# Attention steps in one uniform order, with the output products as four column tiles

**Profile.** One profiled execution on the slowest core, in us unless ns is written; L12 is line 12 of the kernel. 1 busy time (PEld: TensorE's weight loads), 2 busy tenths in 40 slices (PEclk: granted clock), 3 DMA queues, 4 the chain that ended last, 5 costly groups with the idle time before them and its releaser, 6 DMA issues.

```text
span 1452.2 us, 21685 instructions; the slowest of 8 cores (1438.4 to 1452.2 us)
## 1 busy us (share of the span) xinstructions
PE 1347.6 (93%) x7216; PEld 533.5 (37%) x7216; DVE 968.6 (67%) x893; ACT 703.2 (48%) x977; POOL 181.3 (12%) x100
## 2 busy tenths in 40 slices
PE   7888988998999589999999999999999999999999
PEld 3344444444444334423333333333323323232343
DVE  2666647657656444678888686867787988878600
ACT  1233433333333333556666656565666666656400
POOL 0000000000000112312323030220401203030000
PEclk9989999999999799999999999999999999999999
DMA  8636656456553762421332213040403003010120
GB/s 279 195 121 198 182 146 223 160 158 229 165 161 101 241 230 81 152 84 59 115 116 102 72 68 131 8 160 8 160 9 136 32 26 135 9 37 8 37 87 29
DMA packets 83851, 168.78 MB, mean 116 GB/s; under 512 B 5152, under 2 KB 54560, under 8 KB 79136
## 3 DMA queue, kind: packets, MB, share of 16 engines
q1 hardware_dynamic: 83744, 167.40, 34.4%
HBM read 123.34 MB, written 44.04 MB: 115 GB/s over the span
## 4 chain that ended last, share of the span: by engine, by line
PE 72%; DVE 7%; DMA 6%; issue 5%; ACT 4%; SPq 3%; POOL 2%; DVEq 0%; ACTq 0%; POOLq 0%
PE psB L461 28%; PE psB L462 21%; PE psA L462 13%; PE psA L461 9%; DMA arena<-xo 4%; POOL arena L1076 2%; ACT arena L834 2%; ACT arena L805 1%; DMA s_v<-arena 1%; SPq L311 1%; DVE arena L882 1%; DVE arena L867 1%; DMA s_q<-arena 1%; DVE arena L916 1%; DVE arena L868 1%
## 5 line engine op out<-in xcount | busy, mean ns | idle before, releaser
L999 DVE TENSOR_TENSOR arena<-arena 128x2048 f32<-128x2048 f32 (+7 forms) x292 | 603.3, 2066 | 97.6 <-ACT arena L834 58.7
L461 PE MATMUL psB<-arena 128*128 128x512 f32 (+1 forms) x1088 | 512.4, 612 | 14.1 <-DMA arena<-wkv 7.0
L462 PE MATMUL psB<-arena 128*32 128x512 f32 (+9 forms) x3456 | 456.6, 535 | 18.5 <-POOL arena L1076 15.1
L834 ACT ACTIVATE arena<-psA 128x1024 f32<-128x1024 f32 x344 | 341.9, 1021 | 197.1 <-PE psA L462 101.5
L462 PE MATMUL psA<-arena 32*128 32x512 f32 (+7 forms) x1792 | 322.8, 565 | 13.7 <-DMA arena<-s_v 11.2
L461 PEld LDWEIGHTS psB<-arena 128*128 128x128 f32 x1088 | 198.5, 195 | 287.2 <-issue 285.9
L461 PE MATMUL psA<-arena 128*128 128x512 f32 x496 | 234.7, 628 | 44.7 <-DVE arena L910 21.4
L1076 POOL TENSOR_TENSOR arena<-arena 128x512 f32<-128x512 f32 (+1 forms) x80 | 130.5, 1636 | 1132.1 <-ACT arena L834 1114.1
L462 PEld LDWEIGHTS psB<-arena 128*32 128x32 f32 (+1 forms) x3456 | 138.2, 128 | 265.4 <-issue 255.2
L834 ACT ACTIVATE arena<-psB 128x1024 f32<-128x1024 f32 x168 | 171.6, 1021 | 97.2 <-PE psA L462 93.2
L462 PEld LDWEIGHTS psA<-arena 32*128 32x128 f32 (+1 forms) x1792 | 111.9, 181 | 162.0 <-issue 157.2
(11 more groups left out here) (69 smaller groups left out, 530.3 us busy)
## 6 DMA issues: line engine op xcount, KB each, us to landing
arena<-xt SPq DMA_DIRECT2D x8, 2048.0 KB, 12.0
arena<-xr SPq DMA_DIRECT2D x32, 512.0 KB, 6.5
arena<-xo SPq DMA_DIRECT2D x32, 512.0 KB, 6.3
s_v<-arena SPq DMA_DIRECT2D x32, 256.0 KB, 5.0
s_k<-arena SPq DMA_DIRECT2D x32, 256.0 KB, 3.2
s_x<-arena SPq DMA_DIRECT2D x16, 512.0 KB, 4.0
arena<-s_x SPq DMA_DIRECT2D x16, 512.0 KB, 5.6
out<-arena SPq DMA_DIRECT2D x32, 256.0 KB, 2.4
```

Source lines behind the costliest of these rows:

```text
L461: return e.matmul(out, w, x, start=start, stop=stop)
L462: return e.matmul(out, w, x, start=start, stop=stop, skip_group_check=True, tile_position=tp)
L834: e.activation(A(o, 1024), bank3(2 * (k % 3), 0, [[1, 1024]]), AF.Exp).then_inc(a_e, 1)
L999: t = e.tensor_tensor(a3, a3, A3(src + ec, [[512, 4], [1, w]]), OP.add)
```

**Timings so far.**

- time, median of 3 runs: 1483.58 us (1463.26 to 1506.56)
- profiled execution, its own time: 1453.73 us
- its span (slowest core): 1452.2 us; the 8 cores 1438.4 to 1452.2 us
- granted TensorE clock of the cores, mean: 0.970 to 0.981
- TensorE matmul (PE) busy: 1347.6 us, 93%
- VectorE (DVE) busy: 968.6 us, 67%
- ScalarE (ACT) busy: 703.2 us, 48%
- GpSimd (POOL) busy: 181.3 us, 12%
- chain that ended last: PE 72%, DVE 7%, DMA 6%, issue 5%, ACT 4%
- 1040 to 1400 us: PE / ACT / DVE busy: 354.68 / 216.32 / 278.81 us of 360

**Computes.**

```python
xn = _layernorm(x, axis=-1)                       # x: 4 x 4096 x 1024, f32
x = x + attn(xn) + ffn(xn)

# attn: 16 heads, latent of 128
q = rms_norm((xn @ Wq).reshape(b, t, 16, 64)...)
kv = xn @ Wkv
k = rms_norm((kv @ Wk).reshape(b, t, 16, 32)...)
v_c = (kv @ Wv).reshape(b, t, 16, 32)...
scores = einsum(q[..., :32], k) / 8, causal
out = pad(softmax(scores) @ v_c, 32) @ Wo
# ffn: block-quantised to 6 bits (blocks of 32, values on a grid), then
out = xd @ wd.T + bias
```

**Patch.** The blocks of two steps are gone. Each step issues its scores, then the denominators where a quad is due, then the V products of the step before, then its share of unit products. The denominators of a quad stand two steps behind its last. The unit products of a group are spread evenly over its steps from the fourth on (in group 0 from the fifth on), and each is issued as four column tiles of 32 output rows, side by side on the array, in place of one full product. Queues of the other engines follow the new order. The edits of SyncE's queue and some unchanged lines are left out below.

```diff
-    nb = len(steps) // 2
     quad_of = [4 * s[0] + s[1] for s in steps]
-    av_in, den_in = [[] for _ in range(nb)], [None] * nb
-    nxt, closed, waiting = 0, 0, None
-    for b in range(nb):
-        if waiting is not None:
-            den_in[b] = waiting
-            closed, waiting = waiting + 1, None
-        while nxt <= 2 * b and quad_of[nxt] <= closed:
-            av_in[b].append(nxt)
-            if nxt == last[quad_of[nxt]]:
-                waiting = quad_of[nxt]
-                nxt += 1
-                break
-            nxt += 1
-    return steps, first, last, quad_of, av_in, den_in, list(range(nxt, len(steps)))
-
-
-STEPS, FIRST, LAST, QUAD, AV_IN, DEN_IN, AV_TAIL = _plan()
+    return steps, first, last, quad_of
+
+
+STEPS, FIRST, LAST, QUAD = _plan()
 NS = len(STEPS)
-NB = NS // 2
-G_BLOCK = [FIRST[4 * g] // 2 for g in range(4)] + [NB]
-UNIT_RUNS = {1: [2, 1, 1], 2: [3, 3, 2, 2, 2], 3: [2, 2, 2, 2, 2, 1, 1]}
+G_STEP = [FIRST[4 * g] for g in range(4)] + [NS]
+
+DEN_AT = {LAST[q] + 2: q for q in range(15)}
 
 
 def _runs():
 
-    runs = [None] * NB
-    for g in (1, 2, 3):
-        b = G_BLOCK[g] + 1
-        for k in range(8):
-            lo = 8 if g == 1 else 0
-            for n in UNIT_RUNS[g]:
-                runs[b] = (8 * (g - 1) + k, lo, lo + n)
-                lo += n
-                b += 1
+
+    runs = [None] * NS
+    for g in range(4):
+        steps = range(F_FROM if g == 0 else G_STEP[g] + 3, G_STEP[g + 1])
+        first, end = {0: (0, 8), 1: (8, 12)}.get(g, (0, 12))
+        total, done, unit, k = 8 * (end - first), 0, 8 * (g - 1), first
+        for i, s in enumerate(steps):
+            want = total if s == steps[-1] else -(-total * (i + 1) // len(steps))
+            n = min(want - done, end - k)
+            if n > 0:
+                runs[s] = (unit, k, k + n)
+                done, k = done + n, k + n
+                if k == end:
+                    unit, k = unit + 1, first
+        assert done == total, (g, done, total)
     return runs
 
 
+F_FROM = 4
 RUNS = _runs()
-F_BLOCK = {2 + f: f for f in range(8)}
-UNIT_END = {r[0]: b for b, r in enumerate(RUNS) if r and r[2] == 12}
 
 
 def _pairs():
 
-    pair, den, free, e = [], [None] * 16, [], 0
-    for b in range(NB):
-        for half in range(2):
-            if half == 1 and DEN_IN[b] is not None:
-                den[DEN_IN[b]] = len(free)
-                free.append(("ln", DEN_IN[b] + 1))
-            pair.append(len(free))
-            free += [("exp", e + 1), ("exp", e + 2)]
-            e += 2
+    pair, den, free = [], [None] * 16, []
+    for s in range(NS):
+        pair.append(len(free))
+        free += [("exp", 2 * s + 1), ("exp", 2 * s + 2)]
+        if s in DEN_AT:
+            den[DEN_AT[s]] = len(free)
+            free.append(("ln", DEN_AT[s] + 1))
...
@@ -634,12 +622,13 @@
                     if f:
                         e.wait_ge(v_f, f)
                 for k in range(lo, hi):
-                    m = mm(bank(7), A(f_act(t) + 128 * k, 128), A(W + 6144 * half + 512 * k, 512),
-                           k == 0, k == 7)
+                    for c in range(4):
+                        m = mm(bank(7, 0, 512, 32 * c, 32), A(f_act(t) + 128 * k + 32 * c, 32),
+                               A(W + 6144 * half + 512 * k, 512), k == 0, k == 7, tp=(0, 32 * c))
                 if hi == 8:
                     m.then_inc(p_f, 1)
 
-            def unit(u, lo, hi, bk=7):
+            def unit(u, lo, hi, bk=7, tiled=False):
                 j, half = unit_tile(u)
                 if u == 0 and lo == 8:
                     e.wait_ge(w_ld, 32)
@@ -647,11 +636,17 @@
                     e.wait_ge(af_ld[j % 2], 16 * ((j - 4) // 2 + 1))
                 for k in range(lo, hi):
                     if k < 8:
-                        lhs = A(AF_ + 1024 * (j % 2) + 128 * k, 128)
+                        at = AF_ + 1024 * (j % 2) + 128 * k
                     else:
                         e.wait_ge(v_nm, 4 * (j // 4) + k - 8 + 1)
-                        lhs = A(AT + 2048 * ((j // 4) % 2) + 512 * (k - 8) + 128 * (j % 4), 128)
-                    t = mm(bank(bk), lhs, A(W + 6144 * half + 512 * k, 512), k == (8 if u < 8 else 0), k == 11)
+                        at = AT + 2048 * ((j // 4) % 2) + 512 * (k - 8) + 128 * (j % 4)
+                    start = k == (8 if u < 8 else 0)
+                    if tiled:
+                        for c in range(4):
+                            t = mm(bank(bk, 0, 512, 32 * c, 32), A(at + 32 * c, 32),
+                                   A(W + 6144 * half + 512 * k, 512), start, k == 11, tp=(0, 32 * c))
+                    else:
+                        t = mm(bank(bk), A(at, 128), A(W + 6144 * half + 512 * k, 512), start, k == 11)
                 if hi == 12:
                     t.then_inc(p_u, 1)
 
@@ -659,30 +654,27 @@
             e.wait_ge(v_kh, NT)
             e.wait_ge(a_v, NT)
             e.wait_ge(v_qe, NO - 1)
-            for b in range(NB):
-                scores(2 * b)
-                if b == 0:
+            for s in range(NS):
+                scores(s)
+                if s == 0:
                     query_transposes(15)
                     e.wait_ge(v_qe, NO)
                     e.wait_ge(a_tk, NT)
-                if b in F_BLOCK:
-                    ffn_ahead(F_BLOCK[b], 0, 4)
-                if RUNS[b] is not None:
-                    u, lo, hi = RUNS[b]
-                    if u == 0 and lo == 8:
-                        e.wait_ge(v_f, 8)
-                    if lo == (8 if u < 8 else 0) and u:
-                        e.wait_ge(v_u, u)
-                    unit(u, lo, hi)
-                if DEN_IN[b] is not None:
-                    denominators(DEN_IN[b])
-                if b in F_BLOCK:
-                    ffn_ahead(F_BLOCK[b], 4, 8)
-                scores(2 * b + 1)
-                for s in AV_IN[b]:
-                    values(s)
-            for s in AV_TAIL:
-                values(s)
+                if s in DEN_AT:
+                    denominators(DEN_AT[s])
+                if s:
+                    values(s - 1)
+                if RUNS[s] is not None:
+                    u, lo, hi = RUNS[s]
+                    if u < 0:
+                        ffn_ahead(u + 8, lo, hi)
+                    else:
+                        if lo == 8 and u == 0:
+                            e.wait_ge(v_f, 8)
+                        if lo == (8 if u < 8 else 0) and u:
+                            e.wait_ge(v_u, u)
+                        unit(u, lo, hi, tiled=True)
+            values(NS - 1)
...
@@ -818,8 +810,8 @@
 
             for s in range(NS):
                 parts = STEPS[s][2]
-                if s % 2 == 1 and DEN_IN[s // 2] is not None:
-                    reciprocals(DEN_IN[s // 2])
+                if s - 1 in DEN_AT:
+                    reciprocals(DEN_AT[s - 1])
                 for hp in range(2):
                     k = PAIR[s] + hp
                     if s >= 4 and hp == 0:
@@ -1036,18 +1028,19 @@
 
             for i in range(2):
                 e.wait_ge(st_x[i], 16 * 12)
-            for b in range(NB):
-                if b:
-                    add(2 * b - 1)
-                if DEN_IN[b] is not None:
-                    take_values(DEN_IN[b])
-                if b in F_BLOCK:
-                    ffn_rows(F_BLOCK[b])
-                if RUNS[b] is not None and RUNS[b][2] == 12:
-                    evacuate(RUNS[b][0])
-                if DEN_IN[b] is not None:
-                    normalise(DEN_IN[b])
-                add(2 * b)
+            for s in range(NS):
+                if s:
+                    add(s - 1)
+                    if s - 1 == LAST[QUAD[s - 1]]:
+                        take_values(QUAD[s - 1])
+                if s in DEN_AT:
+                    normalise(DEN_AT[s])
+                if RUNS[s] is not None:
+                    u, lo, hi = RUNS[s]
+                    if u < 0 and hi == 8:
+                        ffn_rows(u + 8)
+                    if hi == 12:
+                        evacuate(u)
             add(NS - 1)
             take_values(15)
             normalise(15)
@@ -1080,11 +1073,12 @@
                 e.tensor_tensor(A(XB + 1024 * (j % 2), 1024), A(XB + 1024 * (j % 2), 1024), A(FB, 1024),
                                 OP.add).then_inc(g_xb, 1)
 
-            for b in range(NB):
-                mask(2 * b)
-                if RUNS[b] is not None and RUNS[b][1] == (8 if RUNS[b][0] < 8 else 0) and RUNS[b][0] % 2 == 0:
-                    add_bias(RUNS[b][0] // 2)
-                mask(2 * b + 1)
+            for s in range(NS):
+                mask(s)
+                if RUNS[s] is not None:
+                    u, lo, hi = RUNS[s]
+                    if u >= 0 and u % 2 == 0 and lo == (8 if u < 8 else 0):
+                        add_bias(u // 2)
```

(22 more changed lines are left out.)

**Effect.** The kernel now needs 1.2% more time.

Over 20 runs of each the changed kernel takes 1488.3 us (median, 1474.97 to 1506.74) and the kernel before 1472.74 us (1457.04 to 1532.46). The medians differ by 15.6 us. The ratio is 1.0125 with an interval of 1.0094 to 1.0157, which is some 18 us: the change makes the kernel slower, clear of the noise and by less than 2%.

A forecast was written before the change was run, and what follows sets the result against it. The prediction took TensorE to bound the attention stage. Mask waits of 15 us more, less 6 us saved in turns, gave about 9 us slower: 1490 us, within 1460 and 1512 us.

The forecast's parts named there:

- The total: Whole kernel: 15 us more mask waits less 6 us of turns, about 9 us slower, 1490 us.
- within 2%: Whole kernel: the time stays within 2% of the kernel before, chance 0.79.
- The turns: TensorE's stage changes in attention: 0.70 us a block in place of 0.75 us, about 6 us saved over some 120 blocks.
- Column tiles cost no streaming time: Unit products on TensorE: four column tiles stream like a V product, about 0.86 us, and cost the same.
- The masks: Masked steps of groups 1 to 3: waits of 30 us in place of 14.4 us, 15 us more.
- The size of a single delay: Masked step: mask done 4.13 us behind its scores, 3.0 us of work between, so about 1.2 us late.
- The halving: Masked steps: a wait also delays the following scores, so only every second one is paid, about 2.4 us a quad.
- about one unit product: Work between a masked step's scores and its V products: the unit work there counted as 0.86 us of 3.0 us.
- the yardstick: Masked steps in the old order: 14.4 us of waits, against which the new order's 30 us were set.
- The rival of cheaper turns: Turns between row and column stages cheaper by 0.3 us a block: 36 us, 1450 us; faster by over 2%, chance 0.09.
- The rival of waits at every mask on 128x512: Masked steps: TensorE waits at every wide mask, making the kernel slower by over 2%, chance 0.12.

**Why the prediction was right in its range and short in one term.**

**The main cause.** The change left one step's work between a masked step's scores and its V products. Exponentials, mask and whatever stands ahead of the mask on GpSimd take longer than that. TensorE's waits in the masked steps of groups 1 to 3 rose from 24.0 to 56.3 us. With the masks left out of both kernels these groups took 733.5 us in the new order and 737.8 us in the old; with the masks 778.9 and 761.5 us. And with the V products moved one more step behind, the waits in the masked steps of groups 2 and 3 fell from 31.7 to 7.7 us, below the 12.3 us before the change; in group 1 other waits took their place.

**The total.** The forecast was 9 us slower, 1490 us; measured were 1488.3 us, 1.25% or some 18 us above the kernel before. That 1490 and 1488.3 us lie so near each other is luck: the forecast started from the median of three runs of the kernel before, 1483.58 us, which is 11 us above that of 20 runs (1472.74 us), and it fell short by about as much. (9 us on top of 1483.58 us would have been 1492.6 us.) The direction held, and so did "within 2%"; the size was half.

**The turns: right.** A turn is what a run of matmuls of one kind takes beyond its streaming, before matmuls of another shape start. Forecast was about 6 us less from turns over groups 1 to 3. Measured from the starts of TensorE's stages they fell from 98.4 to 91.6 us.

**Column tiles cost no streaming time: right.** The streaming time of both kernels is the same within the edge of the count (617.3 and 620.4 us). With the unit products as column tiles in the old order, groups 1 to 3 took 754.5 us in place of 761.5 us. With full products in the new order they took 811.4 us, as each unit product then had a turn of its own between the V products and the next scores. So the tiles are what makes one short unit run per step affordable. The Trainium skill, page "TensorEngine Tiling (Array Packing)", section "Key Properties", says that a change of tiling mode drains the engine. The trace agrees: 0.15 to 0.22 us are lost at each change of shape, and none between V products and column-tiled unit products. The same section says that tiles work independently; the four column tiles of a product do so here, side by side in 0.86 us.

**The masks: the step that failed.** The prediction said that a mask on 128x512 would be late by about 1.2 us, that a wait delays the following scores as well, so that only every second one would be paid, and that this came to 2.4 us a quad, 30 us in place of 14.4 us, 15 us more. The rise was 32 us (24.0 to 56.3 us), and a quad waited for 4.7 us on average.

The size of a single delay was near. It had been taken from one mask that was done 4.13 us behind the end of its scores; over the 36 masks on 128x512 of groups 1 to 3 it was 4.3 us on average after the change, against the 3.0 us of other work that the prediction had counted in between. The halving is what failed: behind 31 of these 36 masks TensorE waited for over 0.3 us, and the delays ranged from 3.5 to 6.3 us. Even in the six quads without a bias add between their masks the waits came to 3.8 us a quad (with one wait of 2.5 us for an evacuation among them).

The longest delays (5.8 to 6.3 us) stood behind bias adds in GpSimd's queue, for which the prediction had no term; with the adds moved behind the masks the longest was 5.2 us. A mask of 128x512 takes 1.26 to 1.28 us where nothing is in its way and up to 3.3 us beside VectorE. The line of the masks in the trace of the changed kernel, with minimum, median and maximum in ns:

```profile
L1069 POOL TENSOR_TENSOR arena<-arena x80: 725/1287/3310, 496.0 to 1315.0; 128x512 f32<-128x512 f32 x48, 128x256 f32<-128x256 f32 x32
```

GpSimd's bias adds stood between two masks in three of the twelve quads before the change and in six after it, in the first two quads of each group. These six waited for 5.5 us each. With the adds moved behind the masks they waited for 3.5 us each, 12 us less in all; the sum over all quads fell only from 56.3 to 50.1 us, as in one other quad a bias add that now came later held up the evacuation of bank 7. Behind the longest waits the granted clock fell to 0.5 for a stretch; by half of the length of these stretches that is at most 6.8 us of the waits after the change, against 3.4 us before. What part of the rest is due to the cover having been less than "about one unit product" a step was not tried apart; group 1, which has 32 unit products for 52 steps, waited for 6.1 us a quad, groups 2 and 3 for 3.5 and 4.5 us.

Last, the yardstick was too small. The 14.4 us counted only what the profile names as waits for GpSimd; by the stages' starts the masked steps cost 24.0 us before the change. The estimate and its yardstick were both too small, and their difference too.

**What the prediction left out.** It had no term for two gains. The waits outside the masked steps fell from 19.9 to 13.3 us; among them are those of the old order's score stages behind a run of one product, such as one that began at 1267.41 us and took 1.33 us where 1.07 us is the undisturbed length. This gain was not there when the masks were left out of both kernels (13.9 and 13.4 us). And group 0 got 4 us shorter. So the sum by measured terms, groups 1 to 3 on core 4 and group 0 as a mean of the cores, is: 32.3 us more masked waits, 6.8 us less turns, 6.6 us less other waits, 4 us less in group 0, in all 15 us more; the attention as a whole took 15.3 us longer (960.0 to 975.3 us, mean of eight cores before and of cores 0, 1 and 4 to 7 after).

**The rival of cheaper turns** (36 us faster, if a block's turns were 0.3 us cheaper) did not come about: the turns behaved as the rows of the old kernel showed them. The rival of waits at every mask on 128x512 (slower by over 2%) had its condition nearly met, with 31 of 36 masks, and its price wrong: the kernel was 1.25% slower.

**What to carry to other kernels.**

When a stage of a pipeline is moved nearer to its producer, take the latency of the whole chain at its worst, with the queue of each engine in it and all that can stand in that queue, and compare it with the work left in between; a single well-placed instance gives too small a figure. An even spread of the filling work gives the rare long chains (masked steps) no more cover than the steps that need none. When a queue is put in a new order, look at which of its instructions now stand between the urgent ones: one step's shift put three more bias adds among the masks. If the distance is lengthened, look at what other queue becomes the next one to wait for: with V products two steps behind, the waits named for masks fell from 24.9 to 6.2 us, and 16.6 us of waits for a bank to be evacuated came. Small fillers on TensorE pay if they have the tile shape of their neighbour; in another shape each had a turn of its own, and 33 us were lost over some 200 of them.

**What the hardware showed that was not expected.**

GpSimd and VectorE took turns on these instructions, they did not share. VectorE's add of 128x2048 takes 2.29 us alone. The one that started at 1130.92 us took 4.24 us, and it ended 2.2 us after GpSimd's bias add ended (1130.64 us and 2.36 us: 1133.0 us), about its own undisturbed length. The mask that GpSimd issued at 1132.97 us then took 3.3 us, where undisturbed masks of its shape took 1.26 to 1.28 us, and ended about 1.1 us after that add. The Trainium skill, page "SBUF — State Buffer", section "SBUF: two separate sides", says that the two engines have a pair of ports in common that is locked for a whole instruction, also where VectorE's instruction has two inputs in SBUF and GpSimd's reads there, as these do. The trace agrees, by these times.

The granted clock was 0.81 for some 160 us of the projections on all cores of the profiled execution after the change (in the windows view of cores 0 to 5 from 95 to 256 us, on cores 6 and 7 from 283 us on). In the one before it was so on none, without masks on all eight cores in the new order and on six in the old. An estimate of what it costs a core is 12 us: over 20 runs of the changed kernel the cores with a mean clock above 0.965 took 1460 us on average, those between 0.948 and 0.965 took 1472 us; that these had one such episode more is not shown. What sets it off was not tried. The Trainium skill, page "TensorE: Matmul & The Clock Gate", Part 1, tells of a limit that takes a whole die to 13/16 of the clock. The figure agrees with the 0.81. That it is the whole die does not: in the execution with the bias adds moved, cores 2, 3, 6 and 7 had it and cores 0, 1, 4 and 5 did not, so here it came in pairs of cores.

Behind waits of some us the clock fell. In the changed kernel each of the four stretches at a granted clock of 0.5 in groups 1 to 3 of core 4 began within 1.3 us of the end of a wait of 2.2 to 2.6 us. In the kernel with V products two steps behind, after the wait of 4.31 us that ended at 659.86 us a score stage of 1.07 us took 2.0 us (661.74 to 663.74 us), as at the level of 1.2 GHz in place of 2.4 GHz. The granted clock of that group was 0.93, against 0.98 in the kernel before.
